# Last stage in a new order, with a narrower attention before it and earlier starts of four stages

**Trace summary.** How to read it: one execution, slowest core, us unless ns; L and a number is a source line. 1 busy time by engine, 2 the same in 40 slices (tenths; PEclk the granted TensorE clock), 3 DMA queues, 4 the chain that set the end, 5 groups by cost and what they waited for, 6 DMA issues and landing times.

```text
span 1188.3 us, 25468 instructions; the slowest of 8 cores (1181.6 to 1188.3 us)
## 1 busy us (share of the span) xinstructions
PE 932.8 (78%) x10478; PEld 579.6 (49%) x10499; DVE 717.7 (60%) x1339; ACT 635.7 (53%) x1581; POOL 286.3 (24%) x371
## 2 busy tenths in 40 slices
PE   4576998788774887998589985778878887887875
PEld 4363444566552333345134442456656655655654
DVE  2783102885325998202767746678788788778872
ACT  2753223664217543312156662567777767777774
POOL 1012001012100001001412215345354444436431
PEclk9656997655696989999689996889999999999996
DMA  8000002000000000000222103112222314231210
GB/s 266 3 3 1 1 0 99 5 3 3 1 0 1 1 0 1 0 1 1 77 67 91 40 2 128 37 37 64 86 79 68 129 37 146 51 128 37 68 34 7
DMA packets 14579, 53.49 MB, mean 45 GB/s; under 512 B 2448, under 2 KB 5568, under 8 KB 13568
## 3 DMA queue, kind: packets, MB, share of 16 engines
q1 hardware_dynamic: 13744, 48.63, 13.9%
q10 hardware_dynamic: 720, 3.24, 0.8%
HBM read 31.29 MB, written 1.43 MB: 28 GB/s over the span
## 4 chain that ended last, share of the span: by engine, by line
PE 27%; issue 26%; DVE 21%; ACT 14%; DVEq 3%; POOL 3%; DMA 3%; POOLq 2%; ACTq 1%; SPq 1%
ACT arena L1960 5%; DVE arena L1233 5%; PE ps L1736 3%; PE ps L1788 3%; DVE arena L2092 3%; PE ps L1322 2%; PE ps L1804 2%; PE ps L1353 2%; DVE arena L2058 2%; PE ps L1341 2%; PE ps L1123 1%; POOL arena L733 1%; PE ps L1757 1%; DVEq L2071 1%; DVE arena L2087 1%
## 5 line engine op out<-in xcount | busy, mean ns | idle before, releaser
L1960 ACT ACTIVATE arena<-ps,arena 128x64 f32<-128x64 f32 x304 | 118.3, 408 | 61.0 <-DVE arena L2092 61.0
L2199 POOL TENSOR_TENSOR arena<-arena 128x1024 f32<-128x1024 f32 x38 | 89.4, 2352 | 184.7 <-DVE arena L2063 184.7
L1736 PE MATMUL ps<-arena,pack_tern 128*128 128x512 f32 x228 | 112.9, 627 | 14.6 <-ACT pack_tern L1980 8.7
L827 PE MATMUL ps<-arena,pack_tern 128*128 128x512 f32 x256 | 110.4, 593 | 3.1 <-DVE arena L870 3.1
L1514 DVE TENSOR_REDUCE arena<-ps 128x1 f32<-128x512 f32 x128 | 82.5, 686 | 32.6 <-PE ps L1322 32.0
L249 POOL TENSOR_SCALAR rstd<-mv 128x2 f32<-128x2 f32 (+1 forms) x23 | 5.2, 228 | 364.6 <-DVE mv L222 364.1
L1123 PE MATMUL ps<-arena,pack_const 128*128 128x512 f32 x128 | 68.5, 666 | 23.7 <-DVE arena L1233 23.6
L1460 ACT ACTIVATE arena<-ps 128x1024 f32<-128x1024 f32 x64 | 65.5, 1024 | 35.8 <-PE ps L1341 35.4
L827 PEld LDWEIGHTS ps<-arena,pack_tern 128*128 128x128 f32 x256 | 48.5, 190 | 65.1 <-issue 60.3
L1233 DVE TENSOR_TENSOR_SCAN arena<-arena 128x1024 f32<-128x1024 f32 x32 | 71.4, 2280 | 8.5 <-PE ps L1123 4.9
L307 DVE TENSOR_TENSOR arena<-ps,arena 128x512 f32<-128x512 f32 x4 | 2.8, 692 | 118.8 <-PE ps L835 118.8
(11 more groups left out here) (298 smaller groups left out, 2124.7 us busy)
## 6 DMA issues: line engine op xcount, KB each, us to landing
arena<-arena SPq DMA_DIRECT2D x57, 256.0 KB, 3.8
arena<-in_deep SPq DMA_DIRECT2D x5, 2649.5 KB, 10.8
pack_tern<-in_tern SPq DMA_DIRECT2D x2, 2888.0 KB, 15.2
arena<-arena SPq DMA_DIRECT2D x32, 128.0 KB, 2.3
arena<-scr_k SPq DMA_DIRECT2D x16, 144.0 KB
arena<-in_deep ACTq DMA_DIRECT2D x3, 662.5 KB, 3.9
arena<-in_mod SPq DMA_DIRECT2D x4, 384.0 KB, 7.4
arena<-scr_q SPq DMA_DIRECT2D x16, 72.0 KB
```

What stands on the lines that cost most here:

```text
L827: last = T.matmul(m.ps[:, n % 8, :], w[:, k, j * P:(j + 1) * P], src[:, k, cols], start=k == 0, stop=k == HB - 1)
L1736: last = T.matmul(m.ps[:, at + half, :], f.xa[:, f.at(t)], w.wqkv[:, j * INNER + half * BLK:j * INNER + (half + 1) * BLK], start=True, sto ...
L1960: last = A(f.prob[:, p, :], m.ps[:, SCORES_AT[j // 2] + j % 2, i * SPAN:(i + 1) * SPAN], ACT.Exp, bias=f.nmax[t % 2][:, p:p + 1], scale=f. ...
L2199: return G.tensor_tensor(f.rot[t % 2][:, part], f.rot[t % 2][:, part], f.sin[:, part], ALU.add)
```

**Old kernel.**

- time, median of 3 runs: 1196.87 us (1196.49 to 1220.38)
- profiled execution: span 1188.3 us on the slowest core (8 cores: 1181.6 to 1188.3 us)
- busy, share of the span: PE 78%, PEld 49%, DVE 60%, ACT 53%, POOL 24%
- chain that ended last, by engine: PE 27%, issue 26%, DVE 21%, ACT 14%, POOL 3%, DMA 3%
- 0 to 30 us: PE busy 14.15, DMA share 0.85, granted clock 0.97
- 30 to 90 us (first gated attention): PE busy 40.20, clock 0.59
- 240 to 300 us (second gated attention): PE busy 51.82, clock 0.50
- 640 to 680 us (layer 3's attention): PE busy 38.70, DVE 30.65, ACT 26.91, clock 1.00
- 700 to 1180 us (last stage): PE busy 375.86, DVE 352.80, ACT 331.00, POOL 203.54, clock 0.92

**Computes.**

```python
# L3 attention: 16 heads of 8, sequence 1024
scores = norm * jnp.einsum('hbqk,hbnk->hbqn', Q, K)
attn = jax.nn.softmax(scores, axis=-1)
out = jnp.einsum('hbqv,hve->bqe', jnp.einsum('hbqn,hbnv->hbqv', attn, V), W_out)

# L3 feed-forward: DEPTH 6, HEADS 16, DIM_HEAD 64, WINDOW 32, DIM_INNER 341
for i in range(DEPTH):
    x = attn_layer(shift_tokens(x), Wqkv[i], q_scale[i], k_scale[i], Wo[i]) + x
    x = ffn_layer(shift_tokens(x), ln_g[i], ln_b[i], W1[i], b1[i], W2[i], b2[i]) + x
# attn_layer: q, k = l2norm(q) * qs, l2norm(k) * ks; rotary with a scale; softmax over the
#   window of 32 and the one before it (64 keys), scores times 8; output projection 1024 -> 128
# ffn_layer: layernorm, W1 (128 -> 2 x 341), a * gelu(gate), W2
```

**Modification.** It has several parts. (1) The last stage's loop is reordered: one iteration holds the softmax of visit i, the front part of visit i+1 and the closing steps of i-1 and i-2; banks are assigned anew; the norms are multiplied into both queries and keys on GpSimd; the exponentials have neither `scale` nor `accum_out`, and VectorE sums them; ScalarE copies both sets of turned probabilities; the heads' results are copied in two halves. (2) The inner layers' weights are loaded in two parts. (3) Layer 3's attention has 424 queries (4 x 106) in place of 512; the choice of the core's queries is done by products with picked weights; the first two heads are stacked straight from SBUF; buffers are cleared a stage earlier. (4) Its closing steps, from the turned outputs to the norm's statistics, run in two halves. (5) The gated attentions take the log gate from PSUM directly, with new banks, and start before all projections are read. (6) Dummy products (`keep_busy`) stand ahead of the norms' transposes and of the last stage.

```diff
+QW = 106
+QA = QT * QW
+Q_FIRST = QN - QA
...
+def keep_busy(nc, m, bank, n):
+    one = m.ident.bitcast(BF16)
+    for _ in range(n):
+        nc.tensor.matmul(m.ps[:, bank, :], one[:, 0:P], repeat(one, 2), start=True, stop=True)
+BUSY = (None, (0, 8), (7, 12), (0, 6), (7, 7), (7, 10), (7, 12), (2, 8))
...
 def ln_tensor(nc, pe, m, s, k, which=None):
+    if k > 0 and (which is None or 0 in which):
+        keep_busy(nc, m, *BUSY[k])
...
# gated attention, ScalarE and VectorE
-    act.preload_act_table_set(EXP_LN)
     if g.layer == 0:
-        taken("k")
+        taken("q", (0,))
+        act.preload_act_table_set(EXP_LN)
         soft(0)
+        soft(1)
         taken("low")
-        soft(1)
+        keys(0)
+        decays(0, DECAYS)
         taken("v")
...
+    taken(0)
+    V.memset(g.at[:, :, :, :], 0.0)
+    taken(1)
     running(0)
     differences(0, [*LEVEL_OPS, 1])
-    for i in range(1, NBLK):
-        running(i)
-    V.memset(g.at[:, :, :, :], 0.0)
-    gated_weights(nc, dve, m, g.layer, g.wog, g.wo, g.vd // P)
-    dve.wait_ge(s["proj_read"], gla_jobs(g).index(("gate", 0) if g.layer == 0 else ("q", NBLK - 1)) + 1)
+    dve.wait_ge(s["proj_read"], gla_jobs(g).index(("q", 0)) + 1)
...
# layer 3's attention, TensorE
-    pe.wait_ge(s["chosen"], 1)
-    T.matmul(m.ps[:, 4, :], f.wq, f.hsel, start=True, stop=True).then_inc(s["proj"], 1)
+    for i, at in enumerate(STARTS):
+        last = T.matmul(m.ps[:, 4, 0:QA], f.wq_picked[:, i, :], m.hpad[:, at + Q_FIRST:at + QN], start=i == 0,
+                        stop=i == SPAN_CORES - 1)
...
-            last = T.matmul(m.ps[:, 2 + 2 * (pair % 2) + e, :], f.kst[n % RING][:, kt * P:(kt + 1) * P], f.qst[n % RING],
+            last = T.matmul(m.ps[:, 2 + 2 * (pair % 2) + e, 0:QA], f.kst[n % RING][:, kt * P:(kt + 1) * P], f.qst[n % RING],
...
-                last = T.matmul(m.ps[32 * g:32 * g + 32, 6 + n % 2, 0:P], f.vst[n % V_RING][:, kt, :],
-                                f.prob[:, kt, g * P:(g + 1) * P], start=kt == 0, stop=kt == BT - 1,
+                last = T.matmul(m.ps[32 * g:32 * g + 32, 6 + n % 2, 0:QW], f.vst[n % V_RING][:, kt, :],
+                                f.prob[:, kt, g * QW:(g + 1) * QW], start=kt == 0, stop=kt == BT - 1,
...
# its closing steps, VectorE
-    dve.wait_ge(s["out"], 2)
-    V.tensor_copy(m.x[:, 0:QT, :], m.ps[:, 1, :].rearrange("p (a b) -> p a b", a=QT))
-    ln_block(nc, dve, m, ln, 7, 0)
+    for half in range(2):
+        dve.wait_ge(s["out"], half + 3)
+        V.tensor_copy(m.x[:, 2 * half:2 * half + 2, :], m.ps[:, OUT_BANKS[half], 0:2 * P].rearrange("p (a b) -> p a b", a=2))
+        ln_stats(nc, dve, m, ln, range(2 * half, 2 * half + 2))
+    ln_rest(nc, dve, m, ln, 7)
...
# layer 3's attention, SyncE
+        for n in range(DIRECT):
+            here = f.k_parts[n * KD:(n + 1) * KD, part, :]
+            for other in range(3):
+                sp.dma_start(f.kst[n][3 * KD * part + other:3 * KD * (part + 1):3, :], here).then_inc(s["stack"][n], 16)
...
# last stage, ScalarE
             last = A(f.prob[:, p, :], m.ps[:, SCORES_AT[j // 2] + j % 2, i * SPAN:(i + 1) * SPAN], ACT.Exp,
-                     bias=f.nmax[t % 2][:, p:p + 1], scale=f.ss[t % 2][:, p:p + 1], accum_out=f.rsum[t % 2][:, p:p + 1])
+                     bias=f.nmax[t % 2][:, p:p + 1])
...
# last stage, VectorE
-        dve.drain()
-        dve.wait_ge(s["rnorm"], 2 * t + 2)
-        V.tensor_tensor(f.nmax[t % 2][:, here], f.nmax[t % 2][:, here], f.ss[t % 2][:, here], ALU.mult).then_inc(s["maxima"], 1)
...
         here = f.rsum[t % 2][:, 8 * j:8 * j + 8]
+        V.tensor_reduce(here, f.prob[:, 8 * j:8 * j + 8, :], AX, ALU.add)
+        dve.drain()
         V.reciprocal(here, here).then_inc(s["recip"], 1)
...
# last stage, the order of TensorE's list (the other engines' lists are reordered to match)
+    for i in range(-1, VISITS + 2):
+        here, after, ffn = 0 <= i < VISITS, i + 1 < VISITS, has_ffn(i - 1)
+        outputs(i - 1); turn_keys(i); centre(i - 1); second(i - 2)
+        masks(i, 0); scores(i, 0, range(GROUP)); masks(i, 2); scores(i, 2, range(GROUP))
+        variance(i - 1); queries(i + 1); keys(i + 1); gates(i - 1); probs(i, 0)
+        ungated(i - 1); values(i + 1); probs(i, 1); heads(i, 0); heads(i, 1); turn_queries(i + 1)
...
# last stage, GpSimd
+        if after:
+            clamp(i + 1)
+            scale(i + 1, 0)
+            add_sines(i + 1, 1)
```

More of the change, by code:

```diff
@@ L234, in ln_block, with ln_rest @@
         ln_stats(nc, dve, m, s, parts[p])
-    for p in late:
+    ln_rest(nc, dve, m, s, k)
+def ln_rest(nc, dve, m, s, k):
+    parts = ln_parts(k)
+    for p in range(len(parts) - LATE, len(parts)):
         dve.wait_ge(s["rstd"], LN_PARTS * k + p + 1)
@@ L349, in gla_tensor @@
         elif kind == "low":
-            last = T.matmul(m.ps[0:g.low, n % 8, :], g.w["low"], m.hT[:, cols], start=True, stop=True)
+            last = T.matmul(m.ps[0:g.low, at, :], g.w["low"], m.hT[:, cols], start=True, stop=True)
         elif kind == "z":
@@ L1390, in mha_tensor @@
     turn(HEADS - 1)
-    pe.wait_ge(s["chosen"], 2)
     pe.wait_ge(s["s_read"], HEADS * 2 * QT)
     pe.wait_ge(s["mneg"], HEADS)
[L1396 to L1407, removed]
+    for i, at in enumerate(STARTS):
+        for t in range(QT):
+            T.matmul(m.ps[:, OUT_BANKS[t // 2], t % 2 * P:(t % 2 + 1) * P], f.xT[:, at + t * P:at + (t + 1) * P],
+                     f.picked[:, i, :], start=i == 0 and t % 2 == 0, stop=False, skip_group_check=True)
+    for half in range(2):
+        for t in (2 * half, 2 * half + 1):
+            pe.wait_ge(s["normed"], t + 1)
+            last = T.transpose(m.ps[:, TURNED_BANKS[half], t % 2 * QW:(t % 2 + 1) * QW], f.o[:, t, :], m.ident[0:QW, 0:QW])
+        last.then_inc(s["out"], 1)
+    for half in range(2):
+        pe.wait_ge(s["normed"], QT + half + 1)
+        for t in (2 * half, 2 * half + 1):
+            last = T.matmul(m.ps[:, OUT_BANKS[half], t % 2 * P:(t % 2 + 1) * P], f.oT[:, t * P:(t + 1) * P],
+                            f.wog[:, 0, 0, :], start=False, stop=True, skip_group_check=True)
+        last.then_inc(s["out"], 1)
 def mha_scalar(nc, act, m, s, f, deep_s, deep):
@@ L1504, in mha_vector @@
[L1504 to L1506 removed]
+    gated_weights(nc, dve, m, 3, f.wog, f.wo.rearrange("p (k n) -> p k n", n=P), 1)
+    for half in range(2):
+        cols = slice(half * BLK, (half + 1) * BLK)
+        dve.wait_ge(s["rounded"], half + 1)
+        V.tensor_tensor(f.k_rest[:, cols], m.ps[:, half, :], f.k_parts[:, 0, cols], ALU.subtract).then_inc(
+            s["subtracted"], 1)
@@ L1507, in mha_vector @@
+    for half in range(2):
+        cols = slice(half * BLK, (half + 1) * BLK)
+        dve.wait_ge(s["rounded"], half + 3)
+        V.tensor_tensor(f.k_parts[:, 2, cols], f.k_rest[:, cols], f.k_parts[:, 1, cols], ALU.subtract).then_inc(
+            s["subtracted"], 1)
+    dve.wait_ge(s["rounded"], 5)
+    V.tensor_tensor(f.q_rest, m.ps[:, 4, 0:QA], f.q_parts[:, 0, :], ALU.subtract).then_inc(s["subtracted"], 1)
+    dve.wait_ge(s["rounded"], 6)
     V.tensor_tensor(f.q_parts[:, 2, :], f.q_rest, f.q_parts[:, 1, :], ALU.subtract).then_inc(s["subtracted"], 1)
-    dve.wait_ge(s["vx_read"], 3)
@@ L1618, in mha_sync @@
     sp.wait_ge(s["grouped"], 16 * 6)
-    sp.wait_ge(s["cleared"], 1)
-    for n in range(RING):
+    for n in range(DIRECT, RING):
         stacks(n)
@@ L1767, in probs, with heads @@
         last.then_inc(s["p_made"][j], 1)
-    def heads(t, first):
-        pe.wait_ge(s["p_copied"][first // 4], t + 1)
-        for i in range(first, first + QB // 2):
+    def heads(t, j):
+        pe.wait_ge(s["p_copied"][j], t + 1)
+        for i in range(4 * j, 4 * j + 4):
             for half in range(2):
@@ L1781, in outputs @@
     def outputs(t):
-        w = f.w[VISIT_AT[t][0] % 2]
-        if has_ffn(t - 1):
-            pe.wait_ge(s["added"], t - 1)
-        pe.wait_ge(s["o_copied"], t + 1)
+        layer, c = VISIT_AT[t]
+        w = f.w[layer % 2]
+        if layer > 0 and not follows(t):
+            pe.wait_ge(s["weights_rest"][layer % 2], rest_there(layer))
         for k in range(QB):
-            last = T.matmul(slot(m, Y_BANK, 0), w.wo[:, k, :], f.oT[:, k, :], start=k == 0, stop=k == QB - 1)
+            if k % 4 == 0:
+                pe.wait_ge(s["o_copied"], 2 * t + k // 4 + 1)
+            last = T.matmul(slot(m, *Y_SLOT), w.wo[:, k, :], f.oT[:, k, :], start=k == 0, stop=k == QB - 1)
         last.then_inc(s["y"], 1)
@@ L1804, in first, with gates, ungated @@
         T.matmul(to, w.w1[:, at:at + rows], f.xc, start=True, stop=True).then_inc(s["first"], 1)
-    def firsts(t):
+    def gates(t):
         pe.wait_ge(s["hn"], t)
-        if t + 2 < VISITS:
-            pe.wait_ge(s["products"], 2 * t + 6)
-            pe.wait_ge(s["qk_squared"], 2 * t + 6)
-        for gate in (1, 0):
-            for k in range(3):
-                first(t, k, gate)
+        for k in range(3):
+            first(t, k, 1)
+    def ungated(t):
```

(192 more changed lines are left out.)

466 lines of the change are left out of this document (256 added, 210 removed).

**Outcome.** Faster: a run takes 4.5% less time than it did.

The changed kernel takes 1141.28 us (1138.35 to 1144.88, 4 runs), ratio to the kernel before 0.955, 95% interval [0.9514, 0.9586]: about 54 us faster, where 86 us were forecast; the time lies inside the forecast range of 1080 to 1148 us, near its upper end. (The ratio leaves runs out in which one die ran at a lower clock; the plain median of before includes such runs.)

A forecast was written before the change was run, and what follows sets the result against it. The prediction took the last stage to be bound by its chain between TensorE, VectorE and ScalarE, and the attention before it by TensorE: 1197 - 49 - 12 - 25 = 1111 us, range 1080 to 1148.

The forecast's parts named there:

- VectorE's small multiplication: Last stage: with the norm folded into the queries, VectorE's multiplication of the maxima leaves the chain, 0.94 us a visit.
- The last stage's term: Last stage, 19 visits: accumulator reads and a small VectorE multiplication leave the chain, 2.6 us a visit, 49 us in all.
- the accumulator's reads: Last stage: eight exponentials on the chain no longer accumulate sums; their reads, 207 ns each, save 1.7 us a visit.
- estimated cycle of about 20 us a visit: Last stage: the reordered loop's chain was estimated to go around in about 20 us a visit, from 22.55.
- the second multiplication: Last stage: GpSimd's added multiplication, 1.9 us a visit, was said to have room beside the chain.
- The attention's heads: Attention before the last stage: 424 queries instead of 512 take 17% off exponents' and values' products, saving 12 us.
- The starts of the stages: Preambles: fewer query passes, an avoided round trip, earlier gated attentions, dummy products and halved closing steps, 25 us together.
- the first heads' avoided round trip: Stage 3's preamble: a round trip dropped for the first two heads, within the 25 us for the preambles.
- The two halves of the closing steps and the dummy products: Preambles: closing steps in halves, and dummy products that hold the clock, both within the 25 us.
- The strongest way to the other side: Last stage: added GpSimd, VectorE and ScalarE work lands on the cycle, a visit keeps 22.55 us, kernel 1180 us.

**Why the prediction was right in its direction and too large.**

**The main cause.** The last stage's new loop made the kernel faster. Put alone into the old kernel it gave a ratio of 0.9617 [0.9572, 0.9662], 46 of the 54 us of the whole change (0.955). A visit, one pass of the loop over a 128-token tile, takes 19.69 us instead of 22.55 where nothing disturbs it. Of these 2.9 us, 0.9 hang on the exponentials without accumulated sums: with the sums put back into the changed kernel the visit took 20.62 us. The other 1.9 us come from the rest of the loop, its order, its banks and the norms that GpSimd now multiplies in (VectorE has 14.6 us of work a visit instead of 18.0). These were not tried apart. The trace shows what they change: the scores and maxima go in two halves, and from the end of the first half's scores to the second half's maxima 6.7 us passed before, with projections and a rotation of other visits between them, where now the halves follow one another; and VectorE's small multiplication, 1.73 us on the chain of waits, is gone.

**The last stage's term: right in size by luck, wrong in its reason.** It forecast 2.6 us a visit and 49 us in all; the stage lost 46.7 us on the slowest core and 49.8 us on core 0. But it read the gain off as the durations that leave the chain, 1.7 us for the accumulator's reads and 0.94 us for VectorE's small multiplication. The 0.94 us is the mean of two sorts of records, 1.72 and 0.17 us, and the one on the chain is the long one. With only the accumulated sums taken out of the old loop the kernel became slower, ratio 1.0053 [1.0032, 1.0074]; with them put back into the new loop it was 14 us slower and kept a ratio of 0.9667, where 1.7 us a visit would be 32 us over 19 visits. In the old loop VectorE was as full as ScalarE (53.9 of 67.8 us against 50.9), and the two sums of 0.68 us with their drains took back what the exponentials gave: the visit grew from 22.55 to 23.05 us. The step that failed is to subtract a duration from the chain without asking which engine the replacement falls on. The estimated cycle of about 20 us a visit was met (19.69). The loop would have given 54 us by this visit; six idle times of TensorE, which the old loop does not have and whose cause is open, took part of it back (14.3 us of idle time on the slowest core).

**The work moved to GpSimd.** The prediction said that the new loop has room for the second multiplication beside the chain. It did not: both norms' passes, 1.91 us each, stand on the chain of waits after, in a row of GpSimd passes of 10.5 us. Cutting the pass over the queries to one head of 16 shortened a visit only by 0.62 us, to 19.07 (ratio of the kernel 0.9512 [0.9465, 0.9559], not to be told apart from 0.955), as VectorE's rotation of the keys ends 0.9 us behind it. So the pass is on the chain, but it costs about 0.6 us a visit and not 1.9.

**The attention's heads: too large.** A cut of 17% was forecast for the exponents' products and the products with the values, 12 us. The heads took 6 to 7 us less (127.3 to 120.9 us on core 6), at a granted clock of 0.91 in both. Groups of layer 3's attention in the two kernels, first before (575 to 712 us), then after (575 to 710 us):

```profile
L1322 PE MATMUL ps<-arena 96*128 96x512 bf16 x128 | 47.2, 433 | 12.7 <-DMA arena<-scr_k 9.8 <-DVE arena L1514 2.6
L1353 PE MATMUL ps<-arena 128*32 128x128 f32 x1024 | 42.4, 285 | 0.5 <-ACT arena L1460 0.5
L1341 PE MATMUL ps<-arena 128*128 128x512 bf16 x107 | 35.2, 396 | 4.9 <-DMA arena<-scr_m 3.2 <-issue 0.7
```

```profile
L1382 PE MATMUL ps<-arena 96*106 96x512 bf16 x128 | 50.5, 460 | 22.3 <-DMA arena<-arena 19.4 <-DVE arena L1565 2.9
L1415 PE MATMUL ps<-arena 128*32 128x106 f32 x1024 | 37.2, 263 | 0.5 <-ACT arena L1527 0.5
L1403 PE MATMUL ps<-arena 128*128 128x424 bf16 x128 | 34.7, 353 | 3.3 <-DMA arena<-scr_m 3.3
```

A product with the values fell from 285 to 263 ns, 8% for 17% fewer columns, one of the exponents from 396 to 353 ns, 11%. The score products stream the keys, 512 columns as before, and rose from 433 to 460 ns. In all the values' products gave 5.2 us, the exponents' products about 5.5 us (128 of 43 ns less), and the scores took 3.3 us back. A percentage of columns is not a percentage of time.

**The starts of the stages: the miss.** The earlier starts, the first heads' avoided round trip, the dummy products and the halved closing steps were to bring 25 us; together they brought nothing that can be seen (6 us lost on the slowest core, 2 us gained on core 0). The stages up to layer 3's attention did end 9 to 15 us earlier. Layer 3's attention gave that back: from its first key product to its first score it takes 30.7 us instead of 17.9, because SyncE issues 36 direct stacks of the first two heads one after another, 0.62 us each. With these 36 transfers replaced by the route through DRAM, the rest unchanged, the kernel took 1123.31 us, ratio 0.9425 [0.9385, 0.9465], by the ratios 15 us less than the changed one. This is the step that failed for the size: the prediction counted the round trip that the stacks avoid, which costs 5.6 us, and put the queue that issues them at nothing, where it took 24 us (558.47 to 582.92 us, with six stores among them). Without these transfers the parts of the change outside the last stage are worth 23 us and not 8.

**The two halves of the closing steps and the dummy products.** From the last product with the values to the last stage's first projection it took 13.9 us before and 16.7 us after on the slowest core, 14.0 and 14.4 us on core 0: no gain is seen there. The chain of waits of after, 717 to 725 us:

```profile
717.20 5.30 PE ps L114 x12
722.50 2.09 PE ps L1821 x4
```

The twelve dummy products (L114) hold the last stage's first projection up until 722.50 us. They ran at a granted clock of 0.50 (1.2 GHz), and the projection behind them took 2.09 us at 0.86, where it took 3.77 us at 0.50 before. On core 0 the clock was 1.00 (2.4 GHz) already, and the same twelve took 2.76 us. What the dummies cost or give in sum was read from the traces and not tried by itself.

**The strongest way to the other side** was that a visit keeps its length, for 1180 us. It did not come. One part of it was true: GpSimd's added pass does land on the cycle, at 0.6 us a visit.

**What to carry to other kernels.**

When work leaves one engine of a chain for another, take its price from the row of the engine that gets it, and ask how full that engine is in this stage: with VectorE as full as ScalarE, trading an accumulated sum for a VectorE sum cost 0.5%, and in the new loop, with VectorE relieved, the same trade gave 14 us. A pipelined loop is bound by its cycle from one visit to the next: here the new loop won 46 us, where shortening the exponentials in the old one won nothing. Take the price of an operation on the chain from its record there and not from a mean over all its records (1.73 against 0.94 us). Many small transfers cost their issue in the queue, one after another: 36 at 0.62 us are 22 us, to avoid a round trip of 5.6 us through DRAM.

**What the runs showed of the hardware.**

- A transfer of 8 partitions issued by SyncE held its queue for 0.62 us although it carried only 6.6 or 16 KB (18 of each size).
- In the last stage of the new kernel TensorE had idle times of up to 5.0 us that no semaphore explains, 11 to 14 us in all on every core; 9.0 to 9.9 us of them stayed when the weight loads shrank to 32 columns. The old loop had none.
- The score products with 106 stationary columns took 460 ns in the mean, those with 128 took 433 ns, both with 512 moving columns and at a granted clock of 0.91; the shortest took 379 ns in both. The weight loads beside them rose from 98 to 133 ns. Why was not tried.
- After twelve dummy products at a granted clock of 0.50 the first projection of 4 products took 2.09 us at 0.86; in the kernel before, without them, it took 3.77 us at 0.50.
- A visit of the old loop took 22.55 us at a granted clock of 0.92 and 22.57 us at 1.00.
